# Expert stage in 256-token blocks, the first weight as the stationary operand and split on chip per block, the second bias on VectorE, a longer loop

### What is the reference?

```python
h = tok(x)                                   # 16 x 500 tokens, D = 192
h = h + attn(layernorm(h))
x = layernorm(h)                             # input of the expert layer, E = 8, F = 768
r = relu(einsum('bsd,hd->bsh', x, Wr1) + br1)
score = einsum('bsd,ed->bse', r, Wr2) + br2
_, idx = top_k(score, 2)
w = softmax(where(mask(idx), score, -inf))
for e in range(E):
    mid = relu(einsum('bsd,fd->bsf', x, W1[e]) + b1[e])
    ye = einsum('bsf,df->bsd', mid, W2[e]) + b2[e]
    out = out + w[..., e:e + 1] * ye
return h + out
```

### Which lines change?

A block has 256 rows, handled as two halves of 128 where rows lie on partitions, and there are 70 blocks. W1 and its bias are loaded from HBM for each block (four buffers, the bias through a copy of its split parts in HBM), and ScalarE and VectorE split the weight into its high and low part for the next block while this one is computed. In `up` the weight is the stationary operand and the turned rows are the moving one, so that the hidden values come out turned: the transposes of them, their second pass over PSUM and the buffer `mid` are gone, ReLU is part of the split of the hidden values. The second bias is added on VectorE in a scaled sum of its own; its matmul is gone. The doubled columns of a row are loaded by a second DMA and no longer copied by ScalarE. Per block there are two scattered adds. `up` of a block runs ahead of its own `down`, without the earlier interleaving of two blocks. One pass of the hardware loop holds 32 blocks, and it runs once. The split of W1 and the doubled copy of it ahead of the stage are gone.

```diff
 WEIGHT, TOKEN = 0, 1
-CONSTS = 17
+CONSTS = 14
 TABLE_STEPS = 16
-SLOTS = TOKENS + 128
-BLOCKS = (2 * TOKENS + E * 127) // 128
+BLOCK = 256
+HALVES = BLOCK // 128
+SLOTS = TOKENS + BLOCK
+BLOCKS = (2 * TOKENS + E * (BLOCK - 1)) // BLOCK
 SPARE = E * SLOTS
-ROWIN = ROWLEN + CB + 4
 BIAS = E * (F + C) // 128
...
@@ -261,22 +263,17 @@
...
+            w2_s = sb(ctx, "w2_s", [128, E, FC * 2 * C], R32)
+            w2_v = w2_s[:, :, :].rearrange("p e (c k d) -> p (e c) k d", k=2, d=C)
+            w1_raw = [sb(ctx, f"w1_raw{n}", [128, 2, F]) for n in range(4)]
+            w1_ahl = [sb(ctx, f"w1_ahl{n}", [128, 3, F], R32) for n in range(2)]
+            w1_hb = [sb(ctx, f"w1_hb{n}", [CB + 2, F], R32) for n in range(4)]
+            xb = [sb(ctx, f"xb{n}", [128, HALVES, ROWLEN + CB]) for n in range(4)]
+            midt_hi, midt_lo = (sb(ctx, n, [128, FC, BLOCK], R32) for n in ("midt_hi", "midt_lo"))
+            yb = [sb(ctx, f"yb{n}", [128, HALVES, C]) for n in range(2)]
+            y_lo = sb(ctx, "y_lo", [128, HALVES, C])
+            b2_s = sb(ctx, "b2_s", [128, E, C])
+            y_b2 = sb(ctx, "y_b2", [128, HALVES, C])
             MIX = {"v": 0, "k": 1, "r": 2}
...
-            XT, MID, MT, Y = 0, (1, 2), (3, 4), 5
+            XT, MID, Y = 0, (1, 2, 3), (4, 5)
+            PAIR = FC // len(MID)
+            LO, HI = 0, 1
             UN = 4
-            LONG = 3
+            LONG = 8
             PASSES = (BLOCKS // UN - 2) // LONG
-            assert BLOCKS % UN == 0
-
...
+            def each_block(eng, work):
+                def stretch(n, count):
+                    for j in range(count):
+                        work(j % UN, n + j // UN)
                 stretch(0, UN)
                 with eng.Fori(0, PASSES) as m:
                     stretch(m * LONG + 1, LONG * UN)
...
+                stretch(PASSES * LONG + 1, REST)
...
+                        first = sp.value_load(fill_first[0:1, bass.ds(e, 1)], min_val=0, max_val=SPARE - BLOCK)
+                        for q in range(HALVES):
+                            sp.dma_start(slots[bass.ds(first + q * 128, 128), :], fill_s[:, :]).then_inc(filled, 16)
                     sp.wait_ge(rows_out, 16 * PAIRS)
...
+                    sp.wait_ge(tables, TABLE_STEPS)
+                    sp.wait_ge(bias_out, 16 * 3)
+                    def fetch_stage(j, n):
+                        i = n * UN + j
+                        e = sp.value_load(expert_of[0:1, bass.ds(i, 1)], min_val=0, max_val=E - 1)
+                        wait(sp, s_lo, 2 * (i - 3))
+                        alone(sp)
+                        sp.dma_start(w1_raw[j][:, 0, :], w1a[:, bass.ds(e, 1), :].rearrange("p o f -> p (o f)")).then_inc(stage_in[j], 16)
+                        sp.dma_start(w1_raw[j][:, 1, :], w1b[:, bass.ds(e, 1), :].rearrange("p o f -> p (o f)")).then_inc(stage_in[j], 16)
+                        wait(sp, b_mid, len(MID) * (i - 3))
+                        alone(sp)
+                        sp.dma_start(w1_hb[j][CB:CB + 2, :].bitcast(F32), b1_rows[:, bass.ds(e, 1), :].rearrange("k o f -> (k o) f")).then_inc(stage_in[j], 16)
+                    def fetch_rows(j, n):
+                        i = n * UN + j
+                        wait(sp, e_y, HALVES * (i - 3))
+                        wait(sp, id_set, i - 3)
+                        first = sp.value_load(slot_of[0:1, bass.ds(i, 1)], min_val=0, max_val=SPARE)
+                        rows = slots[bass.ds(first, BLOCK), :].rearrange("(q p) c -> p q c", p=128)
+                        sp.dma_start(xb[j][:, :, 0:ROWLEN], rows).then_inc(block_in[j], 16)
+                        sp.dma_start(xb[j][:, :, ROWLEN:ROWLEN + CB], rows[:, :, HEAD + CA:ROWLEN]).then_inc(block_in[j], 16)
+                    fetch_stage(0, 0)
+                    sp.dma_start(b2_s[:, :, :].rearrange("p e d -> p (e d)"), b2_flat.unsqueeze(0).to_broadcast([128, E * C])).then_inc(b2_in, 16)
+                    sp.wait_ge(filled, 16 * HALVES * (E + 1))
                     for k in range(2):
                         sp.wait_ge(scattered[k], 16 * G * PAIRS)
...
+                    def fetch(j, n):
+                        if isinstance(n, int) and n * UN + j == 0:
+                            fetch_rows(j, n)
+                            return
+                        fetch_rows(j, n)
+                        fetch_stage(j, n)
+                    each_block(sp, fetch)
+                    sp.wait_ge(added, 16 * HALVES * BLOCKS)
...
@@ -568,90 +596,67 @@
                     def turn_in(j, n):
                         i = n * UN + j
...
+                        pe.wait_ge(block_in[j], 32 * (n + 1))
                         wait(pe, e_hi, i)
                         wait(pe, e_lo, i)
...
+                        for q in range(HALVES):
+                            pe.transpose(ps[:, XT, q * 128:(q + 1) * 128], xb[j][:, q, HEAD:HEAD + CA], ident[:, :])
+                            mm = pe.transpose(ps[:, XT, BLOCK + q * 128:BLOCK + (q + 1) * 128],
+                                              xb[j][:, q, HEAD + CA:ROWLEN + CB], ident[:, :])
+                        mm.then_inc(b_xt, 1)
+                    def up(j, n):
                         i = n * UN + j
...
                         pe.wait_ge(e_hi, i + 1)
                         pe.wait_ge(e_lo, i + 1)
...
+                        pe.wait_ge(s_lo, 2 * (i + 1))
+                        wait(pe, e_tlo, len(MID) * i)
+                        own, rest = slice(0, BLOCK), slice(BLOCK, 2 * BLOCK)
+                        for p, b in enumerate(MID):
+                            for m in range(PAIR):
+                                c = p * PAIR + m
+                                cols = slice(c * 128, (c + 1) * 128)
+                                dst = ps[:, b, m * BLOCK:(m + 1) * BLOCK]
+                                for k, (w_part, x_part) in enumerate((
+                                        (w1_ahl[j % 2][:, 0, cols], x_hi[:, own]), (w1_ahl[j % 2][:, 1, cols], x_hi[:, own]),
+                                        (w1_ahl[j % 2][:, 2, cols], x_hi[:, rest]), (w1_ahl[j % 2][:, 0, cols], x_lo[:, own]),
+                                        (w1_hb[j][:, cols], x_lo[0:CB + 2, rest]))):
+                                    mm = pe.matmul(dst, w_part, x_part, start=(k == 0), stop=(k == 4))
                             mm.then_inc(b_mid, 1)
...
+                    def down(j, n, e):
                         i = n * UN + j
...
+                        wait(pe, e_y, HALVES * i)
+                        for p in range(len(MID)):
+                            pe.wait_ge(e_thi, len(MID) * i + p + 1)
+                            for c in range(p * PAIR, (p + 1) * PAIR):
+                                for q in range(HALVES):
+                                    pe.matmul(ps[:, Y[q], 0:2 * C], midt_hi[:, c, q * 128:(q + 1) * 128],
+                                              w2_s[:, bass.ds(e, 1), c * 2 * C:(c + 1) * 2 * C], start=(c == 0), stop=False)
+                        for q in range(HALVES):
+                            main = ps[:, Y[q], C:2 * C]
+                            for c in range(FC):
+                                if q == 0 and c % PAIR == 0:
+                                    pe.wait_ge(e_tlo, len(MID) * i + c // PAIR + 1)
+                                mm = pe.matmul(main, midt_lo[:, c, q * 128:(q + 1) * 128],
+                                               w2_s[:, bass.ds(e, 1), c * 2 * C + C:(c + 1) * 2 * C], start=False, stop=(c == FC - 1))
+                            mm.then_inc(b_y, 1)
+                    def turn(j, n):
                         i = n * UN + j
...
+                        e = pe.value_load(expert_of[0:1, bass.ds(i, 1)], min_val=0, max_val=E - 1)
+                        up(j, n)
+                        if there(i + 1):
+                            turn_in((j + 1) % UN, n + (j + 1) // UN)
+                        down(j, n, e)
                     pe.wait_ge(tables, TABLE_STEPS)
...
                     turn_in(0, 0)
...
+                    pe.wait_ge(hi_set, 2)
+                    pe.wait_ge(lo_set, 2)
+                    each_block(pe, turn)
...
@@ -766,60 +763,56 @@
                     each_turn(act, body)
...
+                    act.wait_ge(w2_raw, 16 * E)
                     for e in (0, E // 2):
...
+                        part = slice(e * FC, (e + E // 2) * FC)
+                        act.activation(w2_v[:, part, HI, :], w2_v[:, part, LO, :].bitcast(F32), ACT.Copy).then_inc(hi_set, 1)
+                    def rows_hi(i):
+                        act.wait_ge(b_xt, i + 1)
+                        act.activation(x_hi[:, :], ps[:, XT, :], ACT.Copy).then_inc(e_hi, 1)
+                    def split_hi(j, n, part):
                         i = n * UN + j
...
+                        ahl, raw = w1_ahl[j % 2], w1_raw[j]
+                        if part == 0:
+                            act.wait_ge(stage_in[j], 16 * 3 * (n + 1))
```

(157 more changed lines are left out.)

174 lines of the change are left out of this document (29 added, 145 removed).

### Where does the old version spend its time?

How to read it: one execution, slowest core, us unless ns; L and a number is a source line. 1 busy time by engine, 2 the same in 40 slices (tenths; PEclk the granted TensorE clock), 3 DMA queues, 4 the chain that set the end, 5 groups by cost and what they waited for, 6 DMA issues and landing times.

```text
span 1271.3 us, 23608 instructions
## 1 busy us (share of the span) xinstructions
PE 1033.7 (81%) x5564; PEld 859.5 (68%) x5565; DVE 750.5 (59%) x1871; ACT 549.4 (43%) x1133; POOL 451.7 (36%) x404
## 2 busy tenths in 40 slices
PE   3977996977787864536059999999999999999995
PEld 1434554644464534334059999999999999999995
DVE  2379996968797958555824444544444444444443
ACT  2356635453454533311424444444444444444442
POOL 0000044442525352443823333333333333333333
PEclk8987978787878786666579999999999999999998
DMA  3000111110202015150212333323233232333232
GB/s 97 13 13 5 33 39 48 36 52 23 64 23 64 23 52 226 47 210 17 62 38 43 45 44 44 44 42 44 42 44 44 41 44 43 44 44 44 41 45 29
DMA packets 73121, 63.43 MB, mean 50 GB/s; under 512 B 24747, under 2 KB 68727, under 8 KB 72439
## 3 DMA queue, kind: packets, MB, share of 16 engines
q0 software_dynamic: 31296, 25.68, 14.0%
q1 hardware_dynamic: 41783, 37.27, 10.0%
HBM read 30.15 MB, written 32.57 MB: 49 GB/s over the span
## 4 chain that ended last, share of the span: by engine, by line
PE 53%; DVE 13%; issue 13%; POOL 11%; ACT 5%; DMA 3%; SPq 1%; POOLq 0%; DVEq 0%; ACTq 0%
PE ps L590 19%; PE ps L614 11%; POOL slots L833 10%; PE ps L600 7%; PE ps L617 6%; DMA slots<-rows_s,posu 3%; PE ps L438 2%; DVE wkv_cols L926 2%; PE ps L574 1%; DVE wkv_cols L933 1%; PE ps L618 1%; DVE late_cols L964 1%; PE ps L576 1%; DVE late_cols L960 1%; DVE st L886 1%
## 5 line engine op out<-in xcount | busy, mean ns | idle before, releaser
L866 POOL DMA_INDIRECT out_rows<-yb,ids x132 | 206.7, 1566 | 387.1 <-DMA out_rows<-yb,ids 234.3
L833 POOL DMA_INDIRECT slots<-rows_s,posu x128 | 193.4, 1511 | 187.5 <-issue 187.5
L1206 DVE SCALAR_TENSOR_TENSOR yb<-ps,xb,y_lo 128x192 f32<-128x192 f32 x132 | 55.2, 418 | 308.2 <-ACT y_lo L798 264.8
L810 ACT ACTIVATE midt_hi<-ps 128x384 fp32r<-128x384 f32 x264 | 115.2, 489 | 231.5 <-PE ps L600 231.5
L614 PE MATMUL ps<-w_s,midt_hi 128*128 x792 | 195.5, 355 | 1.5 <-DVE yb L1206 1.5
L438 PE MATMUL ps<-mixed_cols,late_cols 128*128 128x500 f32 x336 | 156.9, 621 | 20.2 <-DVE mixed_cols L918 18.9
L438 PEld LDWEIGHTS ps<-mixed_cols,late_cols 128*128 128x128 f32 x336 | 66.6, 204 | 102.1 <-issue 84.4
L1221 DVE TENSOR_TENSOR midt_lo<-ps,midt_hi 128x384 fp32r<-128x384 f32 x264 | 133.6, 548 | 0.3 <-ACT midt_hi L810 0.3
L614 PEld LDWEIGHTS ps<-w_s,midt_hi 128*128 128x128 f32 x792 | 125.5, 189 | 4.0 <-issue 2.4
L617 PE MATMUL ps<-w_s,midt_lo 128*128 x792 | 125.5, 267 | 0.0
L617 PEld LDWEIGHTS ps<-w_s,midt_lo 128*128 128x128 f32 x792 | 125.3, 189 | 0.0
(11 more groups left out here) (179 smaller groups left out, 2026.5 us busy)
## 6 DMA issues: line engine op xcount, KB each, us to landing
xb<-slots SPq DMA_DIRECT2D x132, 98.0 KB, 2.0
out_rows<-late_cols SPq DMA_DIRECT2D x8, 750.0 KB
w_s<-in_w SPq DMA_DIRECT2D x4, 1152.0 KB, 8.6
late_cols<-in_x SPq DMA_DIRECT2D x9, 390.6 KB
w1b_hl<-in_w1b SPq DMA_DIRECT2D x4, 768.0 KB, 6.6
w1a_lo<-in_w1a SPq DMA_DIRECT2D x4, 768.0 KB, 12.0
out_rows<-yb,ids POOLq DMA_INDIRECT x132, 3.5
slots<-rows_s,posu POOLq DMA_INDIRECT x128, 4.3
```

The lines of the kernel that those rows point to most:

```text
L810: act.activation(midt_hi[:, half * FC // 2:(half + 1) * FC // 2, :], ps[:, MT[half], 0:F // 2].rearrange("p (c m) -> p c m", m=128), ACT.C ...
L833: pool.indirect_dma_start(out=slots, out_offset=bass.IndirectOffsetOnAxis(posu[:, k, g:g + 1], 0), in_=xrow[:, k, g, :], in_offset=None, b ...
L866: pool.indirect_dma_start(out=out, out_offset=bass.IndirectOffsetOnAxis(ids[j % 2][:, 0:1], 0), in_=yb[j % 2][:, :], in_offset=None, bound ...
L1206: dve.scalar_tensor_tensor(yb[j % 2][:, :], ps[:, Y, C:2 * C], xb[j][:, WEIGHT:WEIGHT + 1], y_lo[:, :], ALU.mult, ALU.add).then_inc(e_y, 1)
```

### How long did it take before?

| what | value |
|---|---|
| time, median of three runs | 1270.62 us |
| profiled execution: its own time, its span | 1273.51 us, 1271.3 us |
| TensorE matmul busy | 1033.7 us, 81% of the span |
| TensorE weight load busy (beside the matmuls) | 859.5 us, 68% |
| VectorE busy | 750.5 us, 59% |
| ScalarE busy | 549.4 us, 43% |
| GpSimd busy | 451.7 us, 36% |
| 700 to 1000 us: TensorE, VectorE, ScalarE, GpSimd busy | 294.62, 143.86, 137.19, 116.18 us |
| 700 to 1000 us: granted TensorE clock, DMA | 1.00, 43 GB/s |
| GpSimd's scattered add to the output (line 866) | 132 issues of 1566 ns, 387.1 us idle before them |
| its median time from issue to landing | 3.5 us |

### Did it help?

Faster: a run takes 7.2% less time than it did.

The kernel takes 1181.82 us (four runs, 1178.7 to 1183.89) against 1272.21 us before: a ratio of 0.9282, 95% interval 0.926 to 0.9305. The profiled execution spans 1176.8 us, before 1271.3 us; TensorE is busy for 82% of it, VectorE for 73%, ScalarE for 53%, GpSimd for 38%, and 119.74 MB are moved where it was 63.43 MB.

What follows compares the result with a forecast made beforehand. TensorE was taken to bound the expert stage: 70 blocks x 7.8 = 546 us, about 12 for filling and draining and perhaps half of 36 lost give 576, after an unchanged 644.50 us. Forecast 1220 us, range 1188 to 1260.

Steps and rivals of the forecast that it cites:

- the price of an up matmul: Expert stage, TensorE: one matmul of 256 columns with the first weight costs 0.13 us, 30 of them a block.
- the time lost between blocks: Expert stage: about 36 us lost in other ways before the change, perhaps half of it left after.
- the time ahead of the expert stage: Before the first row load at 644.50 us: ends with GpSimd's scatter, which stays, so taken as unchanged.
- TensorE bounds it: Expert stage before the change: TensorE busy for 294.6 of 300 us, its steps making 4.48 us a block.
- a load that had to hide: GpSimd's two scattered adds a block, with the wait for both: near 6 us, to hide under 7.8 us.
- the straight line: TensorE step price drawn through 0.105 us at 192 columns and 0.18 at 384, giving 0.13 for 256.
- The block was put at 7.8 us: TensorE's steps for 256 tokens after the change: 7.8 us against 9.0 for two blocks before; 70 blocks, 546 us.
- About 12 us for filling and draining: Ends of the expert stage: about 12 us added to the 546 us of the blocks.
- The rival: Expert stage: VectorE or scattered adds beside weight traffic need over 9 us a block; kernel takes 1290 us; chance slower 0.09.

### Why was the prediction right in sign and too small?

The main cause of the 90 us: the kernel before had two limits of nearly one size in its expert stage, and the change lifted both. TensorE took 4.46 us per 128 rows, and the scattered adds to the output, each waiting for the one before, followed each other at about 4.5 us. A scattered add is GpSimd's indirect DMA that adds 128 result rows to the output. Taking five short matmuls a block out of the kernel before gave 7 us (1266.9 us), with 73.5% of the chain that ended last in the adds; the same with the chain of adds cut in two (every second block writes to another tensor, and an add waits only for the one before the last) gave 77 us (1195.74 us). The change takes 14 short steps per 256 rows from TensorE and issues the adds in pairs, so TensorE sets the time again, at 7.52 us per 256 rows where two blocks took 8.9. With 14 idle transposes (short TensorE steps whose results are not used) put into each block the changed kernel took 1281.47 us, and with a wait between the two adds of a block 1402.95 us: neither half gives the gain without the other. The last figure overstates the second half, as that chain turned at 10.8 us per 256 rows and not at the 9.0 of two adds in the kernel before.

The forecast added up TensorE's steps after the change, and there they do set the block. Three terms of its sum failed, of nearly one size: the price of an up matmul (a matmul with the first weight), the time lost between blocks, and the time ahead of the expert stage, which it took as unchanged. Point by point:

- "TensorE bounds it" named one limit of two. The chain of waits pointed to TensorE alone, and the adds showed only as GpSimd's idle time, most of it ended by the landing of its own add. Between 700 and 1200 us, 71 of 109 adds were issued when the add before had landed. The spacing of 4.5 us alone says little, as there is one add a block, but adds that start on a landing were to be read as a second limit. The forecast came out on the right side in part by luck, because the larger block also pairs the adds, which it counted only as a load that had to hide, near 6 us a pair. Between 700 and 1150 us 56 of 60 pairs started when the pair before had landed, so they hide under the block of 7.52 us with little to spare.
- The price of an up matmul of 256 columns, 0.13 us, was too high; it measures 3.64 / 30 = 0.121 us. The step that failed is the straight line from 0.105 us at 192 columns to 0.18 at 384. Transposes of 128 columns took 0.11 us, no less than steps of 192, so that figure is a floor here, and above it the time goes with the columns: 0.178 x 256 / 384 = 0.119. The Trainium skill, in TensorE: Matmul & The Clock Gate, section LDWEIGHTS, says that a weight load takes its columns divided by 1.2 in ns, 107 ns for 128 columns, however many rows. The 0.105 to 0.11 us of the short steps, each of which loads 128 columns, agree with that; that the weight load is what sets the floor was not tested. The block was put at 7.8 us and took 7.52 to 7.53, which is 19 us over 70 blocks.
- "What comes ahead ends with GpSimd's scatter, which stays" failed. The scatter was held up by work that the change removed: VectorE's split of the first weight. Next to it an issue took 3.0 to 4.9 us and not 1.22. With that work cut, the kernel before took 1263.66 us, about 9 us less, and its stage began at 635.74 us; after the change it begins at 631.37 us, 13 us earlier than before. The rest of the 13 us wasn't taken apart, and some of it varies: two other profiles in which the changed kernel is left as it is ahead of the stage show 637.12 and 638.69 us, and three such of the kernel before 644.07 to 650.38. The Trainium skill has this contention in SBUF — State Buffer, section Who interferes with whom: a VectorE operation with two inputs in SBUF contends with a GpSimd instruction that reads SBUF, copies and casts can contend with it too, and the port pair that they share is held exclusively. The trace agrees: the issue of 573.89 us ended at 578.69, just after VectorE's subtraction and copy had ended at 578.33.
- "About 12 us for filling and draining, and perhaps half of the 36 us lost": 15 us were spent on the ends (5.6 until the first up matmul, 9.7 from the last matmul to the end), and about 3 us of the lost time were left, not 18. The forecast gave no reason for the half. In the kernel before, 17.3 us are lost beyond 4.46 us a block, most of it in the two blocks at each turn of the hardware loop, 1.6 to 1.8 us a turn. The loop of the changed kernel runs once, so it never turns, and that fits; no run of the changed kernel with a loop that turns shows it, so the cause stays open. A longer loop that still turns gives nothing: put alone into the kernel before it took 1279.15 against 1273.97 us, with 6.0 to 7.1 us at each turn between passes.
- The rival, by which VectorE or the scattered adds beside the weight loads need over 9 us a block, didn't come about: VectorE is busy for 80% of the stage while TensorE has 299.90 of 300 us. The weight loads raise the DMA's share to 0.71 and the landing of an add from 3.5 to 5.0 us, which the pairs hide.

The sum of the misses: 13.1 us ahead of the stage, 18.9 in the blocks, about 15 in the losses, less 3 at the ends: the 44 us between the 1220.5 of the sum and the span of 1176.8 us in the profile.

### What carries over to other kernels?

Before pricing a cut on the busiest engine, look for another loop that turns at the same period, above all a DMA that waits for the one before it; a chain of waits names one of two tied limits, and removing work from that one alone pays almost nothing (here 7 us of 69). A matmul step has a floor that narrow moving operands share (here 0.105 to 0.11 us for 128 and 192 columns), and above it the time goes with the columns (0.121 us for 256, 0.178 for 384); a price between is not on a line through the floor. Work that leaves one engine can shorten the critical work of another that merely ran beside it: here GpSimd's scatter, by about 9 us. A second limit that has been lifted can lie close again (here 56 of 60 pairs of adds start on a landing), so look at it before the next cut.

### What did the runs show that was not expected?

- VectorE's long operations on SBUF stretched GpSimd's issue of an indirect DMA, in the kernel before, from 1.22 to as much as 4.87 us.
- A scattered add of 128 rows of 768 bytes lands 3.5 us after its issue and 5.0 us beside 167 GB/s of other traffic; one wait between the two adds of a block cost 3.16 us a block (221.1 us over 70 blocks), more than the 1.3 us worked out from the distance of adds in the kernel before, as the first add of a block took 5.5 us to land, beside the weight loads, and not 3.5.
- With 32 blocks in one pass of the loop, in the kernel before, all engines stopped for about 4 us where the second pass begins, in a place where no wait of theirs ends; the two blocks there lost 7.1 us, where a turn of the loop of 12 blocks costs 1.6 to 1.8 us.
